# Start of a graph attention and mixture-of-experts kernel: 128x128 operands in its small set-up products, another count of warming transposes, a wait ahead of GpSimd's low parts of W1, and another order of the second block on ScalarE

### Which function is being tuned?

```python
def gnn(h, adj, W, a, gamma, beta):           # h = layernorm(x)
    Wh = h @ W
    s1, s2 = Wh @ a[:128, 0], Wh @ a[128:, 0]
    e = s1[:, :, None] + s2[:, None, :]
    e = where(adj > 0, leaky_relu(e, 0.2), -9e15)
    h_prime = softmax(e, axis=2) @ Wh
    return gelu(layernorm(h_prime) * gamma + beta)

def ffn(x, gamma, beta, Wr, br, W1, b1, W2, b2):   # x = layernorm(x)
    xn = layernorm(x) * gamma + beta
    w_full = gates of the two largest of (xn @ Wr + br), softmax over the two
    for e in range(8):
        h = gelu(xn @ W1[e] + b1[e])          # 128 -> 256
        y = y + (h @ W2[e] + b2[e]) * w_full[..., e]
    return y

x = x + gnn(layernorm(x), adj, ...)
x = x + ffn(layernorm(x), ...)
```

### What was edited?

The three small operands of the set-up products (`a_rows`, 2 rows; `gnn_rows` and a row of ones, 1 row; `b1_rows`, 16 rows) become 128x128 tiles (`gnn_rows` 128x256) with zeros in the unused rows; VectorE clears them at its start, and their loads wait for that. The product `W_a` gets 128 columns instead of 2. On TensorE `gnn_rows` moves behind `node_scores.1`, the first block's `up.0.0` moves ahead of `project.1`, and the warming transposes go from 96 to 86: ahead of `probT.0` 13 instead of 20, ahead of `turn_rows` 20 instead of 24, ahead of `ffn_norm.0` 11 instead of 3, ahead of `probT.1` 14 instead of 5, ahead of `logits.0` 5 instead of 6, ahead of `project.1` none instead of 14. On ScalarE `mix.1` (the second block's values) and `turn_rows` go ahead of `softmax.1`, and `gnn_rows` moves back behind `node_scores.1`. On GpSimd `split_W1_lo.2` waits for `f_norm`, the first block's y_norm, and `ffn_norm.0` goes ahead of `logits.0`.

```diff
@@ -44,33 +44,34 @@
 
 PROGRAM = {
     "PE": """
-        warm.0 warm.0 warm.0 warm.0 warm.0 warm.0 warm.0 warm.0 warm.0 warm.0 node_scores.0 turn_W.0 warm.0
-        warm.0 warm.0 W_a.0 warm.0 warm.0 mix.0 warm.0 warm.0 warm.0 gnn_rows.0 scores.0 node_scores.1 warm.0
-        warm.0 warm.0 warm.0 warm.0 warm.0 warm.0 warm.0 warm.0 warm.0 warm.0 warm.0 warm.0 warm.0 warm.0
-        warm.0 warm.0 warm.0 warm.0 warm.0 probT.0 warm.0 warm.0 warm.0 warm.0 warm.0 warm.0 project.0 mix.1
-        scores.1 warm.0 warm.0 warm.0 warm.0 warm.0 warm.0 warm.0 warm.0 warm.0 warm.0 warm.0 warm.0 warm.0
-        warm.0 warm.0 warm.0 warm.0 warm.0 warm.0 warm.0 warm.0 warm.0 warm.0 warm.0 turn_rows.0 warm.0 warm.0
-        warm.0 ffn_norm.0 warm.0 warm.0 warm.0 warm.0 warm.0 probT.1 warm.0 warm.0 warm.0 warm.0 warm.0 warm.0
-        logits.0 warm.0 warm.0 warm.0 warm.0 warm.0 warm.0 warm.0 warm.0 warm.0 warm.0 warm.0 warm.0 warm.0
-        warm.0 project.1 up.0.0 up.0.1 down.0.0 up.0.2 gatesT.0 down.0.1 bias_term.0 up.0.3 up.0.4 down.0.2
...
+        warm.0 warm.0 warm.0 warm.0 warm.0 warm.0 warm.0 warm.0 warm.0 warm.0 node_scores.0 turn_W.0
+        warm.0 warm.0 warm.0 W_a.0 warm.0 warm.0 mix.0 warm.0 warm.0 scores.0 node_scores.1 gnn_rows.0
+        warm.0 warm.0 warm.0 warm.0 warm.0 warm.0 warm.0 warm.0 warm.0 warm.0 warm.0 warm.0 warm.0
+        probT.0 warm.0 warm.0 warm.0 warm.0 warm.0 warm.0 project.0 mix.1 scores.1 warm.0 warm.0 warm.0
+        warm.0 warm.0 warm.0 warm.0 warm.0 warm.0 warm.0 warm.0 warm.0 warm.0 warm.0 warm.0 warm.0
+        warm.0 warm.0 warm.0 warm.0 turn_rows.0 warm.0 warm.0 warm.0 warm.0 warm.0 warm.0 warm.0 warm.0
+        warm.0 warm.0 warm.0 ffn_norm.0 warm.0 warm.0 warm.0 warm.0 warm.0 warm.0 warm.0 warm.0 warm.0
+        warm.0 warm.0 warm.0 warm.0 warm.0 probT.1 warm.0 warm.0 warm.0 warm.0 warm.0 logits.0 up.0.0
+        project.1 up.0.1 down.0.0 up.0.2 gatesT.0 down.0.1 bias_term.0 up.0.3 up.0.4 down.0.2 down.0.3
+        up.0.5 up.0.6 up.0.7 scores.2 ffn_norm.1 down.0.4 down.0.5 logits.1 up.1.0 down.0.6 down.0.7
...
     """,
     "ACT": """
-        node_scores.0 turn_W.0 W_a.0 scores.0 mix.0 gnn_rows.0 softmax.0 split_W1_hi.0 probT.0 node_scores.1
-        split_W1_hi.1 split_W1_hi.2 affine.0 scores.1 split_W1_hi.3 softmax.1 ffn_norm.0 probT.1 turn_rows.0
-        mix.1 up.0.0 up.0.1 up.0.2 gatesT.0 affine.1 up.0.3 up.0.4 up.0.5 up.0.6 up.0.7 ffn_norm.1 softmax.2
...
+        node_scores.0 turn_W.0 W_a.0 scores.0 mix.0 softmax.0 split_W1_hi.0 probT.0 node_scores.1
+        gnn_rows.0 split_W1_hi.1 split_W1_hi.2 affine.0 scores.1 split_W1_hi.3 mix.1 turn_rows.0
+        softmax.1 ffn_norm.0 probT.1 up.0.0 up.0.1 up.0.2 gatesT.0 affine.1 up.0.3 up.0.4 up.0.5 up.0.6
+        up.0.7 ffn_norm.1 softmax.2 up.1.0 probT.2 up.1.1 mix.2 gatesT.1 up.1.2 up.1.3 up.1.4 affine.2
...
     """,
     "DVE": """
         norm_stats.0 mask.0 node_scores.0 mask.1 scores.0 norm_stats.1 probT.0 split_W1_lo.0 project.0
@@ -86,10 +87,11 @@
         down.4.3 down.4.4 down.4.5 down.4.6 down.4.7
     """,
     "POOL": """
-        norm_stats.0 norm_stats.1 project.0 ffn_stats.0 split_W1_lo.2 split_W1_lo.3 logits.0 ffn_norm.0
-        split_b2.0 project.1 norm_stats.2 norm_stats.3 affine.1 normalise.2 ffn_stats.1 ffn_norm.1 normalise.3
-        logits.1 project.2 affine.2 norm_stats.4 ffn_stats.2 ffn_norm.2 normalise.4 project.3 logits.2
-        affine.3 ffn_stats.3 ffn_norm.3 logits.3 project.4 affine.4 ffn_stats.4 ffn_norm.4 logits.4
+        norm_stats.0 norm_stats.1 project.0 ffn_stats.0 split_W1_lo.2 split_W1_lo.3 ffn_norm.0 logits.0
+        split_b2.0 project.1 norm_stats.2 norm_stats.3 affine.1 normalise.2 ffn_stats.1 ffn_norm.1
+        normalise.3 logits.1 project.2 affine.2 norm_stats.4 ffn_stats.2 ffn_norm.2 normalise.4
+        project.3 logits.2 affine.3 ffn_stats.3 ffn_norm.3 logits.3 project.4 affine.4 ffn_stats.4
+        ffn_norm.4 logits.4
     """,
 }
 
@@ -142,15 +144,17 @@
         W_sb = sb("W_sb", [128, D])
 
 
-        a_rows = sb("a_rows", [2, D])
+
+        a_rows = sb("a_rows", [128, D])
         centre = sb("centre", [128, 128])
         W_parts = sb("W_parts", [128, 4 + 2 * D])
         a_cols, WT_centred = W_parts[:, 0:2], W_parts[:, 2:2 + D]
         values_rhs = W_parts[:, 2 + D:4 + 2 * D]
         Wa_cols = W_parts[:, 2 + 2 * D:4 + 2 * D]
         Wa = sb("Wa", [128, 2, D])
-        ones_row = sb("ones_row", [1, 128])
-        gnn_rows = sb("gnn_rows", [1, 2, D])
+
+        ones_square = sb("ones_square", [128, 128])
+        gnn_rows = sb("gnn_rows", [128, 2, D])
         gnn_gain_bias = sb("gnn_gain_bias", [128, 2, D])
         gnn_gamma_sb, gnn_beta_sb = gnn_gain_bias[:, 0, :], gnn_gain_bias[:, 1, :]
         ffn_gamma_sb = sb("ffn_gamma_sb", [128, 1])
@@ -161,7 +165,7 @@
         W1_hi = sb("W1_hi", [128, E, H], F32R)
         W1_lo = sb("W1_lo", [128, E, H], F32R)
         W2_sb = sb("W2_sb", [128, E * HH, D])
-        b1_rows = sb("b1_rows", [E * HH, 128])
+        b1_rows = sb("b1_rows", [128, 128])
         b1_sb = sb("b1_sb", [128, E * HH])
 
 
@@ -238,6 +242,8 @@
         W1_loaded = [sem(f"W1_loaded{part}") for part in range(W1_PARTS)]
         consts_ready, ident_zero, ident_ready = (sem(n) for n in "consts_ready ident_zero ident_ready".split())
         ones_ready, eps_records = sem("ones_ready"), sem("eps_records")
+        rows_clear = sem("rows_clear")
+        A_ROWS_CLEAR, GNN_ROWS_CLEAR, B1_ROWS_CLEAR = 1, 2, 3
         centre_filled, centre_ready = sem("centre_filled"), sem("centre_ready")
         own_built = sem("own_built")
         OWN_ONES, OWN_BELOW, OWN_EACH, OWN_TWO, OWN_READY = 1, 2, 3, 4, 5
@@ -308,7 +314,8 @@
             for part in range(W1_PARTS):
                 rows_of = slice(part * (E // W1_PARTS), (part + 1) * (E // W1_PARTS))
                 sp.dma_start(W1_sb[:, rows_of, :], W1v[:, rows_of, :]).then_inc(W1_loaded[part], 16)
-            sp.dma_start(b1_rows[:, :], b1.rearrange("e (a p) -> (e a) p", p=128)).then_inc(b1_loaded, 16)
+            sp.wait_ge(rows_clear, B1_ROWS_CLEAR)
+            sp.dma_start(b1_rows[0:uses, :], b1.rearrange("e (a p) -> (e a) p", p=128)).then_inc(b1_loaded, 16)
             sp.dma_start(b2_rows[:, :], b2.partition_broadcast(128 // E)).then_inc(b2_loaded, 16)
             sp.dma_start(ffn_gamma_sb[:, :], ffn_gamma.unsqueeze(1)).then_inc(ffn_loaded, 16)
             sp.dma_start(ffn_beta_sb[:, :], ffn_beta.unsqueeze(1)).then_inc(ffn_loaded, 16)
@@ -349,7 +356,7 @@
                 g.memset(st_a[q][:, :, 8], EPS * D)
                 g.memset(st_h[q][:, :, 6:8], 0.0).then_inc(eps_records, 1)
             g.memset(e_base[:, :], E_BASE).then_inc(consts_ready, 1)
-            g.memset(ones_row[:, :], 1.0).then_inc(ones_ready, 1)
+            g.memset(ones_square[:, :], 1.0).then_inc(ones_ready, 1)
             for e in range(E):
                 g.memset(expert_ids[:, :, e:e + 1], float(e)).then_inc(consts_ready, 1)
             for q in range(2):
@@ -375,6 +382,9 @@
 
             for stage, b, e in order("POOL"):
                 if stage == "split_W1_lo":
+                    if b == 2:
+
+                        pool.wait_ge(f_norm, 1)
                     split_low(g, pool, b)
                 if stage == "split_b2":
 
@@ -450,9 +460,11 @@
             a = nc.scalar
 
             scalar.dma_start(W_sb[:, :], gnn_W).then_inc(w_loaded, 16)
-            scalar.dma_start(a_rows[:, :], gnn_a.rearrange("(r k) o -> (o r) k", r=2)).then_inc(w_loaded, 16)
-            scalar.dma_start(gnn_rows[:, 0, :], gnn_gamma.unsqueeze(0)).then_inc(gnn_loaded, 16)
-            scalar.dma_start(gnn_rows[:, 1, :], gnn_beta.unsqueeze(0)).then_inc(gnn_loaded, 16)
+            scalar.wait_ge(rows_clear, A_ROWS_CLEAR)
+            scalar.dma_start(a_rows[126:128, :], gnn_a.rearrange("(r k) o -> (o r) k", r=2)).then_inc(w_loaded, 16)
+            scalar.wait_ge(rows_clear, GNN_ROWS_CLEAR)
+            scalar.dma_start(gnn_rows[0:1, 0, :], gnn_gamma.unsqueeze(0)).then_inc(gnn_loaded, 16)
+            scalar.dma_start(gnn_rows[0:1, 1, :], gnn_beta.unsqueeze(0)).then_inc(gnn_loaded, 16)
 
             def graphs(ap, b):
                 n = BLOCKS[b]
@@ -479,11 +491,11 @@
                 if stage == "turn_W":
 
                     scalar.wait_ge(W_turned, 1)
-                    a.copy(W_parts[:, 0:2 + 2 * D], hid_bank[0][:, 0:2 + 2 * D]).then_inc(W_turned_sb, 1)
+                    a.copy(W_parts[:, 0:2 + 2 * D], hid_bank[0][:, D - 2:3 * D]).then_inc(W_turned_sb, 1)
                 if stage == "W_a":
 
                     scalar.wait_ge(W_a_done, 1)
-                    a.copy(Wa_cols, hid_bank[0][:, 2 + 2 * D:4 + 2 * D]).then_inc(Wa_ready, 1)
+                    a.copy(Wa_cols, hid_bank[0][:, 3 * D:3 * D + 2]).then_inc(Wa_ready, 1)
                 if stage == "gnn_rows":
 
                     scalar.wait_ge(gnn_spread, 1)
@@ -565,6 +577,10 @@
         @block.vector
         def _(dve):
             v = nc.vector
+
```

(51 more changed lines are left out.)

### Where does the old version spend its time?

The page is one execution under the profiler, slowest core; times in us unless marked ns, Lnnn a source line. Parts: engine busy times, 40 slices in busy tenths (PEclk is TensorE's granted clock), DMA queues, the critical chain, the costliest instruction groups (busy, mean ns, idle before and its releaser), DMA issues.

```text
span 152.7 us, 3127 instructions; the slowest of 8 cores (147.3 to 152.7 us)
## 1 busy us (share of the span) xinstructions
PE 143.3 (94%) x1019; PEld 134.6 (88%) x1019; DVE 102.4 (67%) x455; ACT 84.3 (55%) x171; POOL 43.2 (28%) x77
## 2 busy tenths in 40 slices
PE   5999785997999999999999999999999999999991
PEld 5879675986999999999879998998988999999991
DVE  0225597499999899985797966385793527536543
ACT  3243866757389638788394787427064362256220
POOL 6302153396726321532823033002222002200000
PEclk9999997899999999999999999999999999999999
DMA  3779910000000100000001000000200000020001
GB/s 110 229 185 289 290 39 2 2 0 0 2 4 0 36 4 0 0 0 0 4 2 52 0 6 0 0 0 0 71 4 0 0 4 0 0 69 0 4 0 52
DMA packets 8919, 5.58 MB, mean 37 GB/s; under 512 B 948, under 2 KB 8392, under 8 KB 8904
## 3 DMA queue, kind: packets, MB, share of 16 engines
q1 hardware_dynamic: 8752, 5.33, 12.6%
q10 hardware_dynamic: 152, 0.07, 0.2%
HBM read 4.34 MB, written 1.05 MB: 35 GB/s over the span
## 4 chain that ended last, share of the span: by engine, by line
PE 66%; DVE 4%; issue 1%; DVEq 0%
PE y_bank L820 33%; PE hid_bank L852 9%; PE hid_bank L853 8%; PE hid_bank L858 8%; PE bank_c L938 2%; DVE acc L592 2%; PE bank_b L950 2%; PE bank_a L962 1%; PE bank_b L862 1%; PE bank_a L862 1%; DVE x_norm L598 1%; DVE mask L663 1%; PE bank_a L976 1%; DVE score L669 0%; PE bank_a L969 0%
## 5 line engine op out<-in xcount | busy, mean ns | idle before, releaser
L468 ACT ACTIVATE hid<-hid_bank,b_sb 128x384 f32<-128x384 f32 (+2 forms) x80 | 44.9, 601 | 35.0 <-PE hid_bank L858 28.0
L820 PE MATMUL y_bank<-W_sb,hid 128*128 128x128 f32 x504 | 60.9, 275 | 0.9 <-DVE acc L592 0.9
L820 PEld LDWEIGHTS y_bank<-W_sb,hid 128*128 128x128 f32 x504 | 59.4, 192 | 1.8 <-issue 1.2
L592 DVE SCALAR_TENSOR_TENSOR acc<-y_bank,gate,acc 128x128 f32<-128x128 f32 x126 | 36.2, 344 | 21.8 <-PE y_bank L820 21.2
L852 PE MATMUL hid_bank<-xn_hi,W_lo 128*128 128x384 f32 (+2 forms) x80 | 30.3, 380 | 0.1
L853 PE MATMUL hid_bank<-xn_hi,W_hi 128*128 128x384 f32 (+2 forms) x80 | 27.9, 349 | 0.0
L858 PE MATMUL hid_bank<-xn_lo,W_hi 128*128 128x384 f32 (+2 forms) x80 | 27.1, 349 | 0.0
L869 PE MATMUL hid_bank<-ident 128*128 128x128 f32 x96 | 17.4, 343 | 1.6 <-POOL ident L341 1.6
L869 PEld LDWEIGHTS hid_bank<-ident 128*128 128x128 f32 x96 | 15.4, 185 | 1.6 <-POOL ident L341 1.6
L852 PEld LDWEIGHTS hid_bank<-xn_hi,W_lo 128*128 128x128 f32 x80 | 15.1, 189 | 1.5 <-ACT hid L468 0.3
L858 PEld LDWEIGHTS hid_bank<-xn_lo,W_hi 128*128 128x128 f32 x80 | 14.9, 188 | 1.5
(11 more groups left out here) (132 smaller groups left out, 170.6 us busy)
## 6 DMA issues: line engine op xcount, KB each, us to landing
W_sb<-L_ffn_W_dram SPq DMA_DIRECT2D x4, 256.0 KB, 6.5
x_in<-x_dram SPq DMA_DIRECT2D x2, 256.0 KB, 6.0
adj_in<-adj_dram SPq DMA_DIRECT2D x2, 256.0 KB, 5.8
out_dram<-acc SPq DMA_DIRECT2D x2, 256.0 KB, 3.4
x_in<-x_dram SPq DMA_DIRECT2D x2, 192.0 KB, 4.7
adj_in<-adj_dram SPq DMA_DIRECT2D x2, 192.0 KB, 4.6
out_dram<-acc SPq DMA_DIRECT2D x2, 192.0 KB, 2.1
x_in<-x_dram SPq DMA_DIRECT2D x1, 128.0 KB, 2.8
```

The lines of the kernel that those rows point to most:

```text
L468: a.activation(hid[e % NH][:, h, 0:tokens], hid_bank[m % NHB][:, 0:tokens], ACT.Gelu, bias=b1_sb[:, m:m + 1]).then_inc(act[m], 1)
L592: ins = v.scalar_tensor_tensor(acc[q][:, j, :], y[:, j * D:(j + 1) * D], gate[q][:, j, e:e + 1], acc[q][:, j, :], ALU.mult, ALU.add)
L820: ins = t.matmul(y[:, j * D:(j + 1) * D], hid[e % NH][:, h, cols], W2_sb[:, e * HH + h, :], start=(h == 0), stop=(h == HH - 1))
```

### What were the times without the change?

| | before |
|---|---|
| time, median of 3 | 154.12 us |
| times | 153.87, 154.12, 154.83 us |
| profiled execution: span of the slowest core | 152.7 us |
| spans of the 8 cores | 147.3 to 152.7 us |
| TensorE busy | 143.3 us (94%) |
| VectorE busy | 102.4 us (67%) |
| ScalarE busy | 84.3 us (55%) |
| GpSimd busy | 43.2 us (28%) |

### What did the forecast say?

The slowest core sets the time: 147.3 - 0.9 = 146.4 us, plus 1.4, gives 147.8 if all cores rise early; 150.5 if one stays late. Between these, weighted slightly towards the second, it took 148.6 us, range 146.9 to 151.8.

### What happened to the run time?

Change in run time: -3.5%.

The changed kernel takes 148.94 us (median of 4: 148.53 to 149.24) against 154.38 us (median of 4, one execution more than the three above) for the kernel before. The ratio is 0.9648 (95% interval 0.9613 to 0.9684), so it is faster by 3.5%. The profiled execution took 148.91 us, with a span of 147.2 us on its slowest core.

A forecast was written before the change was run, and what follows sets the result against it.

The forecast's parts named there:

- the second loss: On core 5, TensorE slow again after the 2.31 us wait for y_norm; expected to go, worth 1.6 us there.
- The early clock: Set-up on TensorE: full tiles remove slow, nearly empty products; if every core rises early, 147.8 us, slightly over even chances.
- a case with a core still late: Rival: one core's clock still rises late and keeps about 2.7 of the 3.8 us; 150.5 us, slightly under even chances.
- the new order and the shorter queue: TensorE ahead of probT.0: scores.0 no longer behind gnn_rows, fewer transposes; the shorter queue returns 1.1 us on a late core.
- The wait for y_norm: GpSimd's W1 subtractions slow VectorE's y_norm on every core; holding them back brings it about 1.9 us forward, 0.9 counted.
- The slack behind VectorE: Up to the first block's experts, ScalarE's softmax, then busy VectorE hold most of y_norm's 1.9 us; 0.9 us counted.
- The prediction's likelier case: Every core rises early: slowest core 147.3 - 0.9 = 146.4 us, time 147.8 us; slightly more than even chances.
- 1.4 us between span and time: Added to the slowest core's 146.4 us to give a time of 147.8 us.
- more transposes fill the gap, so the second loss goes: TensorE around the wait for y_norm: more warming transposes there were expected to end the second loss, 1.6 us on core 5.
- The prediction's strongest way to the other side: Fewer warming transposes and the new order drop some core's clock during the first block's experts, some 3 us more: 157 us.

### Why was the prediction right, and where its sum was off?

The forecast was 148.6 us (146.9 to 151.8); 148.94 us was measured.

**The main cause** is that no core loses 5 us to TensorE's lower clock any more; the time is the slowest core's. In the traced execution of the kernel before, three of eight cores ran their first 13 to 15 us mostly at the lower clock, and two of these fell back to it once more behind TensorE's wait for y_norm, the first block's normalised activations. These two took 152.6 and 152.7 us, undisturbed cores 147.3 to 147.4. In the 14 further executions whose cores are listed the slowest took 152.5 to 153.6 us. Two parts of the change end this, and each was run by itself. The full 128x128 operands of the small set-up products end the late rise: alone they bring 154.52 us to 150.96 us, and with the small operands put back in the changed kernel it takes 151.57 us. GpSimd's wait, which holds its subtraction of W1's parts until y_norm is done, ends the second loss: alone it brings 154.80 us to 152.25 us, and with the wait taken out of the changed kernel it takes 152.06 us.

**The early clock: right.** The prediction said that full operands remove the nearly empty products, and the clock rises early on all cores. It gave this slightly more than even chances, beside a case with a core still late. With the full operands alone all eight cores ran twenty warming transposes in 2.35 us, where late cores of the kernel before had needed 3.16 to 3.97 us. Over all traces, no core of 40 with full operands was still at the lower clock at 8.5 us, and 13 of 24 with the small ones were. The prediction also credited the new order and the shorter queue with 1.1 us on a late core. That part wasn't needed: the old order with full operands has no late core. Nor was it enough: the case with a core still late was priced at 150.5 us, and with the small operands put back in the changed kernel 151.57 us was measured. The Trainium skill, "TensorE: Matmul & The Clock Gate", section "What's actually happening", says that the throttled state is the default and activity releases it. The traces agree with the direction: with 2-row and 2-column products in between, core 5 was still at 199 ns a transpose at 11 to 15 us, and with full ones at 122 ns from 9.2 us. Making only the first two products full gives 151.82 us. Which property of a nearly empty product keeps the clock down, its rows, its columns or its short time, no run here separates.

**The wait for y_norm: right as to its cause and its worth on an undisturbed core.** The prediction said that GpSimd's subtraction of W1's parts slows VectorE's y_norm, and that this costs 0.9 us on every core and, on a late one, 1.6 us more by the second loss of clock. y_norm went from 1.62 to 0.60 us (the prediction had 0.8 for it, from a mean in which the slowed ones are counted), and the negated maximum of 3 numbers per row ahead of it from 1.22 to 0.15 us. Together that is 2.1 us, not 1.9. From the turning of the first block's probabilities to that of its gate parts an undisturbed core took 18.07 us before, 17.21 after, and 17.24 with the wait alone: 0.8 to 0.9 us, and all of it the wait's. A late core with the wait alone took 150.4 us instead of 152.7, and its clock stayed at 1.000 where it had been 0.989. The second loss was not one of late cores only: in the kernel before it also hit two cores that had risen early (150.2 and 149.1 us) and spared one late core (150.7 us). The Trainium skill, "SBUF — State Buffer", section "SBUF: two separate sides", calls the port pair that VectorE and GpSimd share an exclusive lock, held for a whole instruction. The trace agrees: a VectorE operation of 0.15 us lasted 1.22 us, about as long as one of the two subtractions (2.52 us together), while four statistics operations, with one input each, took 0.86 us beside the subtractions and 0.86 us without them.

**The slack behind VectorE: right.** The prediction counted only 0.9 us of the 1.9 us that it had y_norm gain, since VectorE holds the rest. In the changed kernel TensorE's wait for VectorE's gate parts grew from 0.49 to 2.24 us. Putting the second block's values back behind its softmax on ScalarE took 1.1 us of that wait away and changed nothing at the end: 148.76 us. So that part of the change, the second block's values ahead of its softmax, gains nothing that can be measured.

**The sum: two terms off.** The prediction's likelier case was a slowest core of 146.4 us and 1.4 us between span and time. The slowest core took 147.2 us, and the difference was 1.7 us. The 1.4 set a median time against the span of one execution; in every execution that has both on record the difference is 1.7 to 1.9 us. An undisturbed core gained 1.5 us (147.3 to 145.8), more than the 0.9 counted, because with full operands it starts the turning of its first probabilities 0.7 us earlier as well (10.53 against 11.21 us). Two things that the sum lacked work against this. The first was there before: VectorE waits for the second block's adjacency on some cores, 1.37 us on the slowest core of the changed kernel, whose probabilities are turned at 11.42 us instead of 10.53, and 2.48 us on a core of the kernel before that took 150.2 us. The sum started from a core that had no such wait. Second, the step "more transposes fill the gap, so the second loss goes" missed that a gap of about the same size would open at the gate parts. Behind it three of eight traced cores, the slowest among them, have a granted clock of 0.66 from 28 to 33 us; in the four executions 13 of 32 cores show the mean clock of 0.988 that these three have. This costs up to about 0.8 us: two cores that were level at 10.4 and 10.5 us ended at 146.5 and 145.8 us. The prediction's strongest way to the other side, the clock falling while the first block's experts run, thus did occur, but at 0.8 us and not at the 3 us more that would have made it 157. That the value of 148.6 us came so near to 148.94 is in part luck: it was weighted towards a case with a late core, which did not occur, and the terms that the sum lacked made up for that.

**What stays open.** Full operands and the wait were not run together without the other reorderings. Their single gains add up to 6.1 us, more than the 5.4 us of the whole change. As the time is that of the slowest core, such gains need not add, so this doesn't show what the other reorderings and the new count of warming transposes bring. And only one execution of each kernel has a trace; that the untraced slowest cores were late for the same reason is taken from their spans and clocks.

### What carries over to other kernels?

With a program on many cores, read the list of cores before any engine's busy share: here 5.4 us lay between cores that ran the same instructions, and warming transposes with a mean of 199 instead of 118 ns told which clock they had. A forecast for the slowest core has to count the waits that only some cores have: four of the eight waited for the adjacency before, up to 2.48 us. Make the small set-up products between warming transposes full-sized, and look for every TensorE wait of about 2 us or more in this stretch: the one that is closed can reopen at the next join. Work of GpSimd that isn't urgent should be held behind VectorE's operations on the chain, as a VectorE operation of 0.15 us cost 1.22 us beside it.

### What did the runs show of the hardware?

- Nearly empty products kept TensorE at its lower clock on some cores: with them in the set-up 13 of 24 traced cores were still at half speed at 8.5 us, one of them at 11 to 15 us, although the profile has it busy for all of the time since 1.6 us. With full ones none of 40 was. A late start of the set-up isn't the reason: a core of the changed kernel that began its three warming transposes at 5.98 us was at the full clock by 7.8 us, and two cores of the kernel before that began them at 5.54 us were not until after 14 us.
- The clock fell on some cores after waits of 2.1 to 2.5 us, both at y_norm and at the gate parts, and on none when the longest wait at those two places was 1.16 us. One wait of 2.02 us, ahead of the first block's probabilities, left its core's clock at 1.000. Which cores it hit changed from execution to execution.
- The profile's granted clock reads 1.00 on core 5 before from 10 to 15 us, although its transposes took 199 ns, against 0.68 from 25 to 30 us, where five took 1.27 us instead of the 0.71 of another core. Ahead of the first rise only the durations told the lower clock here.
- VectorE's statistics operations were not slowed by GpSimd's subtraction (0.86 us for four with and without it); the normalisation (1.62 instead of 0.60 us for two) and an operation of two inputs (1.22 instead of 0.15 us) were.
